# Node tiles four half steps behind the edge blocks, and a new order on TensorE

**Trace summary.** How to read it: one execution, slowest core, us unless ns; L and a number is a source line. 1 busy time by engine, 2 the same in 40 slices (tenths; PEclk the granted TensorE clock), 3 DMA queues, 4 the chain that set the end, 5 groups by cost and what they waited for, 6 DMA issues and landing times.

```text
span 3471.9 us, 49266 instructions
## 1 busy us (share of the span) xinstructions
PE 2204.6 (63%) x9074; PEld 1031.4 (30%) x9074; DVE 2705.5 (78%) x6191; ACT 1299.9 (37%) x2406; POOL 2554.2 (74%) x2508
## 2 busy tenths in 40 slices
PE   5981113656665566664666666665778778878776
PEld 1220012222222333332222322222444444444433
DVE  6998778877776777776898888897877777777775
ACT  0003443433332333332455555554433333333333
POOL 4777777777775777776877777774677777777776
PEclk9995555766665666666787777888766665666666
DMA  1116883544443545543555555555322222222221
GB/s 41 26 25 200 294 278 103 138 127 125 125 124 88 81 77 78 81 77 83 114 135 129 131 131 131 128 130 127 65 61 60 62 59 59 60 59 59 57 56 20
DMA packets 359958, 347.58 MB, mean 100 GB/s; under 512 B 163898, under 2 KB 246125, under 8 KB 359880
## 3 DMA queue, kind: packets, MB, share of 16 engines
q1 hardware_dynamic: 284614, 272.64, 25.0%
q0 software_dynamic: 75264, 74.16, 17.6%
q10 hardware_dynamic: 2, 0.00, 0.0%
HBM read 194.66 MB, written 155.75 MB: 101 GB/s over the span
## 4 chain that ended last, share of the span: by engine, by line
POOL 28%; issue 19%; DVE 10%; PE 8%; ACT 2%; DMA 1%; DVEq 1%; ACTq 0%; POOLq 0%; SPq 0%
POOL GF L569 20%; POOL out L643 8%; PE bank L1578 3%; PE bank L1570 2%; DVE HN L1283 2%; DVE xcn L1295 1%; DVE X1S L1225 1%; DVE X1S L1228 1%; ACT sqn L749 1%; ACT HTN L764 1%; DMA GF<-ag,eidx 1%; PE bank L1619 1%; DVE OB L1290 1%; DVE lnn L1275 1%; DVE lns L1241 1%
## 5 line engine op out<-in xcount | busy, mean ns | idle before, releaser
L569 POOL DMA_INDIRECT GF<-e,eidx x784 | 770.4, 983 | 270.6 <-issue 226.8
L643 POOL DMA_INDIRECT out<-XD,sidx x392 | 412.2, 1052 | 130.3 <-issue 116.6
L569 POOL DMA_INDIRECT XD<-in_x,gidx x392 | 389.0, 992 | 159.2 <-issue 126.5
L569 POOL DMA_INDIRECT GF<-ag,eidx x392 | 382.6, 976 | 157.2 <-issue 118.9
L569 POOL DMA_INDIRECT GF<-xx,gidx x392 | 406.1, 1036 | 119.5 <-issue 119.5
L1452 PE MATMUL bank<-ident,HP 128*128 128x128 f32 x196 | 54.6, 434 | 253.7 <-DVE HP L974 253.7
L1436 PE MATMUL bank<-ohc,ohp 128*128 128x392 bf16 x784 | 197.4, 339 | 27.2 <-DVE ohc L915 21.7
L1680 PE MATMUL bank<-ident,ZD 128*65 128x128 f32 x392 | 104.6, 418 | 143.0 <-DVE ZD L1395 143.0
L1688 PE MATMUL bank<-HT,gw 128*64 128x512 f32 x196 | 188.0, 1061 | 0.0
L1690 PE MATMUL bank<-HTD,gw 128*64 128x512 f32 x196 | 187.1, 1057 | 0.0
L625 POOL TENSOR_TENSOR X<-X,bnrow 128x512 f32<-128x512 f32 x98 | 128.3, 1313 | 72.0 <-DMA X<-in_x 71.1
(11 more groups left out here) (264 smaller groups left out, 6161.6 us busy)
## 6 DMA issues: line engine op xcount, KB each, us to landing
xx<-xxt SPq DMA_DIRECT2D x98, 272.0 KB, 4.3
e<-MT SPq DMA_DIRECT2D x196, 128.0 KB, 1.9
xt<-in_x SPq DMA_DIRECT2D x97, 256.0 KB, 4.7
X<-in_x SPq DMA_DIRECT2D x97, 256.0 KB, 4.3
out<-OB SPq DMA_DIRECT2D x97, 256.0 KB, 2.5
hdp<-HDT SPq DMA_DIRECT2D x49, 256.0 KB, 3.1
xs<-GF SPq DMA_DIRECT2D x49, 256.0 KB, 3.1
m1p<-M SPq DMA_DIRECT2D x49, 256.0 KB
```

What stands on the lines that cost most here:

```text
L569: pool.indirect_dma_start(out=dest, out_offset=None, in_=table[:, :], in_offset=bass.IndirectOffsetOnAxis(ap=index, axis=0)).then_inc(land ...
L643: pool.indirect_dma_start(out=out[:, :], out_offset=bass.IndirectOffsetOnAxis(ap=sidx[:, NG - 1 - m, k:k + 1], axis=0), in_=XD[:, NG - 1 - ...
```

**Old kernel.**

| what | before |
|---|---|
| time, median of 3 runs | 3478.87 us (3478.16 to 3480.21) |
| profiled execution | 3473.94 us, span 3471.9 us |
| VectorE (DVE) busy over the span | 2705.5 us, 78% |
| GpSimd (POOL) busy over the span | 2554.2 us, 74% |
| TensorE (PE) busy, granted clock over the span | 2204.6 us, 63%, 0.691 |
| from 1750 to 2280 us (33 pairs of the stage) | DVE 472.03, PE 347.41, ACT 280.28, POOL 397.34 us busy, clock 0.78 |
| GpSimd's first gather of the stage; pace of its gathers | 1607.73; one in 1.25 us, 8 in a pair |
| GpSimd's additions (L625 twice in a pair, L627 once) | 1.25 us each at the start of the stage |
| last node result of the stage (L1290); VectorE's first work behind the barrier (L1338) | 2414.99; 2419.52 |
| GpSimd's first gather of the next stage (L569) | 2419.74, after 37.99 us of waiting for the last store to `ag` |
| GpSimd's first write of results in the next stage (L643) | 2455.04, after 10.00 us of waiting for VectorE |

**Task.**

```python
h = jnp.maximum(_layernorm(x, axis=-1), 0.0)
x = x + _L1_gnn_ref(h, edge_index, W1, b1, W2, b2)
# _L1_gnn_ref: edges and self loops
deg = jax.ops.segment_sum(jnp.ones_like(dst, dtype=x.dtype), dst, num_segments=N)
h = jax.nn.relu(gcn_conv(x, src, dst, deg_inv_sqrt, W1, b1))
out = jax.nn.relu(gcn_conv(h, src, dst, deg_inv_sqrt, W2, b2))
# gcn_conv
h = x @ W
msg = h[src] * norm[:, None]
return jax.ops.segment_sum(msg, dst, num_segments=x.shape[0]) + b
```

**Patch.** The node stream is moved four half steps behind the edge stream on every engine (`NLAG = 4`, in `tile_at`), so the first two pairs have no node tiles and two more steps stand at the end. GpSimd's additions to the node tiles move by the same two steps. TensorE runs a half step as second layer, flags (first half step only), rows of the node result, turn, rows of the edge result, first layer, turn of the edge rows. Turning back the edge result (`src_rows`) and its copy (`src_result`) go from the second to the first half step, and the store to `ag` follows two pairs behind instead of three. The two opening calls for tile 0 on ScalarE and VectorE fall into the loop.

```diff
--- before.py
+++ after.py
@@ -31,6 +31,7 @@
 assert (ND - 1) * GN < N and LASTP * R == N - (ND - 1) * GN and NG == ND
 NQ = NG // 2
 XT = 3
+NLAG = 4
 DEG_STEP = 38
 XD_CHUNKS = (20, 16, 9, 3, 1)
 assert CH * P >= NG * K and PAD > N and NG % 4 == 2 and HB * 4 <= 2048
@@ -311,7 +312,7 @@
 
 
         def tile_at(n, j, half, by):
-            q, h = (half - by) // 2, (half - by) % 2
+            q, h = (half - by - NLAG) // 2, (half - by - NLAG) % 2
             return 2 * (n + q) + h, 2 * ((j + q) % 4) + h
 
         def back(n, j, rounds, by):
@@ -513,7 +514,7 @@
                             for h in range(2):
                                 held(sp)
                                 sp.dma_start(slab(hss_g, NG - 2 - 2 * m + h).rearrange("p (k c) -> p k c", c=C), HS[i % 2][:, :, h, :]).then_inc(s_hw[i % 2], 16)
-                        m, i, _ = back(n, j, rounds, 3)
+                        m, i, _ = back(n, j, rounds, 2)
                         if half and not outside(m, NQ):
                             sp.wait_ge(s_mt, m + 1)
                             for h in range(2):
@@ -524,7 +525,7 @@
                 for t in range(8):
                     load_node(t, t)
                 load_src(1, 1)
-                pairs(sp, step, 3, late=1)
+                pairs(sp, step, 2 + NLAG // 2, late=1)
                 for s in range(2):
                     sp.wait_ge(s_hw[s], 32 * last_round(s, 2, NQ))
                     sp.wait_ge(s_aw[s], 32 * last_round(s, 2, NQ))
@@ -613,18 +614,25 @@
 
             for s in range(2):
                 pool.wait_ge(c_ew[s], 2 * 32 * last_round(s, 2, NQ))
+            def shift_nodes(n, j):
+                for half in range(2):
+                    t, u = tile_at(n, j, half, 0)
+                    if not outside(t, ND):
+                        pool.wait_ge(s_nl[u], 16 * (t // 8 + 1))
+                        pool.tensor_tensor(X1[u][:, :, :], X1[u][:, :, :], bnrow[:, 1:2, :].to_broadcast([P, R, C]), ALU.add).then_inc(s_n1, 1)
+
             for n in range(NQ):
                 j = n % 4
                 need(pool, s_row, s_row_at(n - 4, "scaled"))
                 for h in (1, 0):
                     for k in range(K):
                         gather(E2G[j][:, k, h, :], e2, eidx[:, NG - 2 - 2 * n + h, 1, k:k + 1], c_g[j])
-                for half in range(2):
-                    t, u = tile_at(n, j, half, 0)
-                    pool.wait_ge(s_nl[u], 16 * (t // 8 + 1))
-                    pool.tensor_tensor(X1[u][:, :, :], X1[u][:, :, :], bnrow[:, 1:2, :].to_broadcast([P, R, C]), ALU.add).then_inc(s_n1, 1)
+                shift_nodes(n, j)
                 pool.wait_ge(s_xsl[n % 2], 16 * (n // 2 + 1))
                 pool.tensor_tensor(XSL[n % 2][:, :, :], XSL[n % 2][:, :, :], bnrow[:, 1:2, :].to_broadcast([P, 2 * K, C]), ALU.add).then_inc(s_xs1, 1)
+
+            for n in range(NQ, NQ + NLAG // 2):
+                shift_nodes(n, n % 4)
 
 
             for s in range(2):
@@ -806,17 +814,15 @@
                         src(src_root, 0)
                     node(node_out, 2)
                     node(node_turned, 0)
-                    if half:
+                    if not half:
                         src(src_result, 2)
-                    else:
                         src(src_square, 0)
                     node(node_hidden, 1)
                     if half:
                         src(src_turned, 0)
                     node(node_square, -1)
 
-            node_square(0, 0)
-            pairs(act, gcn1, 2)
+            pairs(act, gcn1, 1 + NLAG // 2)
             ended(act)
             barrier(act, 4)
 
@@ -1330,8 +1336,7 @@
                         src_scan(*back(n, j, rounds, 1)[0:2], high=not half)
 
             src_cells(0, 0)
-            node_centre(0, 0)
-            pairs(dve, gcn1, 3)
+            pairs(dve, gcn1, 2 + NLAG // 2)
             ended(dve)
             barrier(dve, 4)
 
@@ -1630,18 +1635,18 @@
                         if not outside(n - by, NQ):
                             part(*back(n, j, rounds, by)[0:2])
 
-                    node(node_rows, 3)
+                    node(node_layer2, 2)
                     if not half:
                         src(src_flags, 1)
-                    node(node_layer2, 2)
+                    node(node_rows, 3)
                     node(node_turn, 0)
-                    if half:
+                    if not half:
                         src(src_rows, 2)
                     node(node_layer1, 1)
                     if half:
                         src(src_turn, 0)
 
-            pairs(pe, gcn1, 2)
+            pairs(pe, gcn1, 2 + NLAG // 2)
             ended(pe)
             barrier(pe, 4)
 
```

**After the run.** Change in run time: +1.0%.

The kernel became slower: 3516.26 us, median of three runs (3509.15 to 3517.76), against 3478.87 us. The ratio is 1.0101, with a 95% interval of 1.0079 to 1.0124. The profiled execution took 3517.76 us, with a span of 3515.9 us; that of the kernel before took 3473.94 us.

A forecast was written before the change was run, and what follows sets the result against it. It took VectorE as busy nearly all of each 16.06 us pair in the middle of the first graph convolution. Middle 8 us plus ends 8 us made 16, shaded to 11: 3490 us, range 3466 to 3508.

The forecast's parts named there:

- its term for the middle: Middle of the first graph convolution: the edge result's copy, moved into the first half step, adds 8 us net.
- The ends of the stage: Start, drain and barrier of the first graph convolution: the later node stream leaves 8 us added.
- 11 us saved at the start: First two pairs have no nodes, so the third pair's edge work starts near 1645, not 1656.07: 11 us saved.
- 25 us added by the drain: Stage's end: four half steps hold nodes alone, some 6.2 us each without edge work, 25 us added.
- 6 us absorbed behind the barrier: Next stage's first gather lands during the drain; loading stored rows still takes some 3.5 us, so 6 us are absorbed.
- GpSimd would not win it back: Next stage: GpSimd waits for VectorE's first result, so it can't win back the remaining 8 us.
- The copy on ScalarE: First half step: the 0.59 us copy delays activation and node square, 0.5 us in about half of 49 pairs: 12 us.
- TensorE's new order does not touch this loop; I expect nothing from it: TensorE in the middle: second layer, flags and rows already ended before the turn could start, so no effect.
- the way to the other side: Second half step, shortened without the copy, halves 34.8 us of waits (about 25 us): 3462 us; faster by over 0.2%: 0.27.

**Why the prediction was wrong.**

It forecast 3490 us, slower, with a range to 3508 us; measured were 3516.26 us. The direction was right and the size was not: the sum of 16 us, 8 for the middle of the stage and 8 for its ends, shaded to 11, was too small, and its term for the middle had the right sign for a wrong reason.

**The main cause of the measured outcome** is the middle of the stage, where a pair of edge blocks with two node tiles went from 16.08 to 16.63 us, 25 us over 46 pairs, and in it the first half step of a pair. There VectorE waits for a loop that the engines' fixed orders close. VectorE normalises a node tile; TensorE turns it and then computes the first layer of the tile before; ScalarE copies the turned tile, activates that first layer and then squares the next centred tile; and only behind this square can VectorE normalise the next tile. The change lengthens this loop on TensorE. It puts four turns of the edge result between the node's turn and the first layer: the stretch from ScalarE's copy of the turned tile to the activation went from 1.48 to 2.22 us. With that move alone, without the lag of the node stream and without the second layer first, the kernel took 3505.76 us (ratio 1.0082) and the middle grew by 29 us. With only ScalarE's copy of the edge result put back in the second half step, the kernel took 3516.58 us (ratio 1.0119); with the four turns then set behind the first layer instead of ahead of it, 3503.75 us (1.0062), and the middle fell by 16 us.

**The ends of the stage, forecast at +8 us**, were well sized term by term and 4 us short in sum. They come from the lag, by which the node stream runs four half steps behind the edge stream. Forecast were 11 us saved at the start, 25 us added by the drain (the node work left once the edge work is over), 6 us absorbed behind the barrier; measured were 9.4, 26.5 and 5.2, in sum about +12. With the lag alone the ratio was 1.0038, about 13 us; in its profiled execution the ends make 9.7 us and the middle 3.3. That GpSimd would not win it back also held: it started its gathers early and then waited 19.24 us for VectorE's first result instead of 10.00.

**The copy on ScalarE, forecast at 12 us less 4**, is the step that failed. The prediction looked for the cost of the moved edge result on ScalarE, whose copy takes 0.59 us. With only that copy put back in the second half step the kernel took 3516.58 us, no less than the changed one. The cost was on the engine that the step left out: TensorE's four turns, 0.6 us at 2.4 GHz and 1.06 us at 1.2 GHz, ahead of the first layer. And a slow first layer does not absorb them, as the prediction had it for the copy; it makes them worse, since the turns are slow then too. The stretch from copy to activation grew by 0.66 us in the slow first half steps (1.82 to 2.48) and by 0.50 in the fast ones (1.08 to 1.58).

**"TensorE's new order does not touch this loop; I expect nothing from it"** was wrong as well. In a pair of kernels that differ only in this order, with the lag in both, it took the ratio from 1.0038 to 1.0063, which is 9 us, and the middle of the profiled executions from 743.2 to 757.9 us. The step's argument was that second layer, flags and rows end before the turn can start. That is so, and it is what hurts: they end earlier than before, and TensorE stands idle for longer right ahead of the turn, 112.3 us against 69.0 from 1750 to 2280 us. In the first half steps the first layer then ran at the lower clock level in 28 of 39 cases instead of 18 of 40. Six transposes of the identity, done in this idle time ahead of the turn in each first half step, gave 13.3 us of the middle back (ratio 1.0063 to 1.0026) and brought the share to 20 of 40. The granted clock around such a gap in the changed kernel, in windows of 5, 3 and 4 us (width, busy time and instructions of TensorE, its weight loads, VectorE, ScalarE and GpSimd, then granted clock, DMA share and GB/s):

```profile
2380.00:2385.00 5.00, 4.61 (x24) 1.90 (x23) 4.88 (x8) 2.87 (x5) 4.02 (x4) 0.66 0.20 71
2385.00:2388.00 3.00, 0.46 (x4) 0.22 (x3) 2.90 (x7) 0.88 (x2) 2.53 (x2) 0.91 0.77 201
2388.00:2392.00 4.00, 3.91 (x12) 2.08 (x12) 3.56 (x7) 1.71 (x3) 2.95 (x4) 0.50 0.63 86
```

TensorE had 4.61 us of work in the first five microseconds and 0.46 us in the next three, and for the four behind them, with the turn and the first layer in them, the clock was 0.50 of full, 1.2 GHz; the four first-layer matmuls took 2.08 us where 1.13 us is their time at full clock. The Trainium skill, "TensorE: Matmul & The Clock Gate", section "What's actually happening", says that the array's clock has just these two levels and goes by how busy it has lately been; the rows agree.

**The second half step** was named as the way to the other side: with the edge result gone from it, it should win up to 25 us. It did get shorter, from 9.63 to 9.38 us from normalised tile to normalised tile, some 12 us over the middle. The first grew from 6.37 to 7.20 us. The stretch from copy to activation fell by 0.55 us there (1.90 to 1.35), but the normalisation is stretched more (0.96 to 1.39 us), and VectorE's wait for the square in it was only about 0.4 us a pair to begin with. The prediction had placed all of the 34.8 us of waiting in the second half step; of the 1.05 us a pair that it makes, about 0.65 us belong to the loop of the first half step, and this part grew to about 1.3 us.

On one path from the kernel before to the changed one, the middle is 739.9 us before, 743.2 with the lag, 757.9 with TensorE's second layer first as well, 751.2 with the edge result turned back in the first half step behind the first layer, 767.2 with it ahead of the first layer, and 765.1 with ScalarE's copy moved too. The two large steps are the order with its lower clock (+15 us, 9 us by the ratios) and the place of the four turns (+16 us, 20 us by the ratios).

What stays open is how far this sharing depends on the path, since the causes do not add up: the move alone gives 29 us, some 10 of them by an estimate from a lower clock in the second half steps that the changed kernel does not have. It was also not tried whether filling the gap in the changed kernel itself would bring back its middle. The pieces and the counts of slow first layers come from one profiled execution of each kernel.

**What to carry to other kernels.**

Find the loop in which the busiest engine waits for its own result, and follow it through every engine: an instruction that is moved costs where it lands in such a loop, on each engine that it has a part on, and is not won back in a half step where the engine has other work. "It ends before the next can start" is not the same as free on TensorE: work done earlier leaves one long gap right ahead of the next critical matmuls, and they may then run at half the clock. A lag between two streams is paid at the stage's ends, and an early start of the next stage's gathers is worth only what the first consumer really waited for them.

**What the runs showed of the hardware.**

Doing more on TensorE made a kernel faster: six transposes of the identity in each first half step (0.82 us at full clock), done while TensorE waited for VectorE, took the middle of the stage from 757.9 to 744.6 us. The mean granted clock does not tell a slower kernel from a faster one. From 1700 to 2360 us it was 0.79 before and 0.82 in the slower changed kernel; what counts is which matmuls the slow stretches fall on.

The stretching of VectorE's instructions beside GpSimd's additions moved and changed little in sum: 1.86 us a pair before, 1.97 with the lag alone, 2.01 with lag and order, 1.94 in the changed kernel, 1.85 with the move alone, and about 2.1 in the two kernels with the gap filled and with the result turned back behind the first layer. In the kernel before, 1.7 us a pair of it fall on instructions during which one of GpSimd's additions ran. It fell on instructions that read two tensors in SBUF or copy from it. In the changed kernel the normalisation (0.69 us undisturbed) took 1.08 us on average, and a copy of flags of 0.14 us took 0.83. The result's sum, which reads one operand from PSUM, kept its 0.68 us in every kernel:

```profile
L1289 DVE SCALAR_TENSOR_TENSOR HN<-xcn,lnn 128x512 f32<-128x512 f32 x65 | 70.4, 1084 | 2.2
...
L1296 DVE TENSOR_TENSOR OB<-bank,X 128x512 f32<-128x512 f32 x64 | 43.7, 683 | 1.0
...
L1226 DVE COPY FLG<-flags 128x8 bf16 x32 | 26.5, 827 | 0.0
```

These are groups of the changed kernel from 1750 to 2280 us: busy us, mean ns of one, idle before. The Trainium skill, "GPSIMD Engine Reference", section "Specifications", says that GpSimd shares its SBUF interfaces with VectorE, with contention for instructions with two SBUF inputs or in a two-port mode; the rows agree for the instructions with two SBUF inputs, and no row shows which mode the copy ran in.
